# Contractions over 192 features in blocks of 128 and 64 rows, and row-maxima transposes behind a slot's products, in a fused Fourier, attention and mixture-of-experts block

## The chip, the core and the metric

The kernel runs on one core of a Trainium2 chip. The time is device microseconds of one execution; lower is better. Five engines work beside each other and meet at semaphores: TensorE (PE; PEld is its weight load), VectorE (DVE), ScalarE (ACT), GpSimd (POOL) and SyncE (SP), which only issues loads and stores. Before the change three timed runs gave 262.28, 266.18 and 266.4 us, a median of 266.18.

## What is computed

The input is x of shape (4, 192, 16, 16). Three layers follow one another; all arithmetic is f32 (TensorE takes an f32 product in two passes, which the profile shows as two instructions):

```python
x = fourier_mix(x) + x                       # fft2, 8 blocks of 24x24, relu, softshrink, irfft2
t = x as 4 x 256 tokens of 192 features
h = layernorm(t)                             # no scale, no shift
q, k, v = split(h @ w_qkv + b_qkv)           # 12 heads of 16 columns
t = t + softmax(q k^T * 16**-0.5) v @ w_proj + b_proj
h = layernorm(t)
probs = softmax(h @ w_gate + expert_bias); the top 2 of 16 experts, renormalised
t = t + shared(h) + sum over the two experts of p * expert(h)
# shared and each expert: (silu(h @ wg) * (h @ wu)) @ wd, 384 hidden columns
```

So 192 features are contracted four times over all tokens: for queries and keys, for values, for the router's logits, and for the shared expert's gate and up products.

## The kernel before

Each engine has its own program, written out by hand; the order in it is the order of execution, and `wait_ge` on a semaphore is where it waits for another engine. One semaphore counts one kind of event (`qk_done`, `smax_ready` and so on).

**How 192 features lie.** The normalised tokens are transposed by TensorE and copied by ScalarE (L524, L543) as two halves of 96 rows (CH = 96), k = 0 and 1. Row 96 of the second half is a row of ones, and the weights have their bias in that row, so that a bias is added by the product itself. Each contraction is then two products, of 96 and 97 rows; the tiles have 128 partitions, the rest is zero, and the products run over all 128. GpSimd fills the zeros and ones at the start (L413 to L424).

**Attention.** Queries and keys of four heads (a group, three per image, twelve in all) lie in one tile, each head in a strip of 32 rows with 16 in use. `project_qk(m)` (L1030) makes them for group m, four products of 256 columns into one PSUM bank, and ScalarE copies them out in one go (`queries_keys`, L530). `project_v(b)` (L1042) makes an image's values in bank 7, and ScalarE copies them (L538). A slot n is two heads; SPAN = 24 slots, six to an image, an even and an odd slot to a group. The softmax needs each row's maximum ahead of the exp:

- `pair_for_max(n)` (PE, L1055) makes the scores with queries as rows; `maxima(n)` (DVE, L710) reduces them to negated maxima.
- `maxima_rows(g)` (PE, L1067) transposes a group's maxima into bank 5; `shift_queries(g)` (DVE, L717) adds them to the queries, in a row that the keys meet with a one.
- `pair_scores(n)` (PE, L1082) makes the scores with keys as rows, already less the maximum; ScalarE takes the exp (L571).
- `attend` (PE, L1096) multiplies by the values, for a group, two slots later; `normalise` (DVE, L723 to L731) divides. `project_out(b)` (PE, L1110) follows when an image is done, and `add_attention` (DVE, L737) adds the result to the tokens.

The maxima run three slots ahead of the scores (LEAD = 3). The loop over slots on TensorE is, before the change:

```python
if n % 2 and n + 1 < SPAN:
    maxima_rows((n + 1) // 2)
for part in range(2):
    pair_scores(n, part)
for part in range(2 if n + LEAD < SPAN else 0):
    pair_for_max(n + LEAD, part)
if n % 2 == 0 and n:
    attend(n // 2 - 1)
```

then `project_out` at the third slot of an image, `project_v` at the fifth, and in odd slots `project_qk` three groups ahead, as long as there is one. VectorE's loop is: in odd slots the shift for the next group, the maxima of slot n + 3, and in even slots `normalise`. A pair of slots without `project_out` or `project_v` is called quiet below.

**Routing and experts.** After attention `tokens_for_experts` (PE, L1207) transposes the normalised tokens of an image. `gate_logits` (L1213) makes 16 logits for each tile of 128 tokens: first for six tiles, then, when the last image is there, for two. VectorE does the top 2 and the sorting of tokens from these, and GpSimd gathers them. `shared_gate_up(u)` (L1159) makes the shared expert's gate and up columns for half of the tokens and 128 hidden columns, six calls: u = 0 ahead of the logits, 1 and 2 beside the routing, 3 ahead of the loop over experts, 4 and 5 behind it. The loop over experts already splits 192 features into 128 and 64 rows (L1267 and L1274); the change leaves it as it is.

**Loads.** SP issues nearly all loads in one order. VectorE waits for the loads of the query, key and value weights (L665) and spreads them into strips (L669) ahead of its next work, the clipping of the Fourier layer (L675).

## Time and profile before

The profiled execution took 261.8 us; the times by runs are above.

| | before |
|---|---|
| time of the profiled execution | 261.8 us |
| span, first to last instruction | 259.5 us |
| TensorE busy (share of the span) | 233.8 us (90%) |
| VectorE, ScalarE, GpSimd busy | 149.5, 113.6, 64.1 us |
| TensorE's share of the chain that ended last | 79% |
| mean granted TensorE clock | 0.981 |

A row of the chain of waits gives the start, the length and the work: the engine, the tile written and the line. A row of the timeline gives start, length, engine, line, operation, what is written and read, how many instructions were merged, and in brackets how long the engine had been idle and what ended that. A product's end is modelled; the start of the next weight load tells better when a block of products ended.

### The profile page before, as it was taken

Reading aid. Unit: us, or ns where it says so; the run is one execution under the profiler, and the core shown is the slowest. Engines: PE = TensorE matmul, PEld = TensorE weight load, DVE = VectorE, ACT = ScalarE, POOL = GpSimd, SP = SyncE. Lnnn points to the kernel's source line nnn. Section 1 sums busy time; section 2 is a strip of 40 time slices with the busy share of each in tenths; the row PEclk is TensorE's granted clock in tenths of the full one; section 3 lists DMA queues with packets and bytes.
Section 4 is the critical chain, followed back from the end, with each engine's and each line's share of the span. In section 5 each row is a group of like instructions: output and inputs, shape, how many; then the busy total and the mean of one; then the engine's idle time right before and its main releaser. Section 6 shows DMA issues by size and latency. Waiting matters only on the chain.

```text
span 259.5 us, 5793 instructions
## 1 busy us (share of the span) xinstructions
PE 233.8 (90%) x2030; PEld 165.8 (64%) x2030; DVE 149.5 (58%) x331; ACT 113.6 (44%) x193; POOL 64.1 (25%) x68
## 2 busy tenths in 40 slices
PE   2999988799999999987698699999999999998982
PEld 2989866567677677663597478455555555644871
DVE  0228568476756666566534875565666665666183
ACT  0353145344424434436234022666575675665403
POOL 8600022000000000000510065265564465551100
PEclk9999999999999999999799899999999999999997
DMA  7999999874000000001820001112111111120343
GB/s 182 244 226 289 352 366 285 252 241 142 1 3 0 3 0 3 0 0 58 265 77 0 0 0 45 33 48 59 50 45 47 59 47 45 45 45 33 102 158 121
DMA packets 23815, 25.77 MB, mean 99 GB/s; under 512 B 4912, under 2 KB 22514, under 8 KB 23794
## 3 DMA queue, kind: packets, MB, share of 16 engines
q1 hardware_dynamic: 19666, 20.30, 27.0%
q0 software_dynamic: 2304, 4.72, 6.0%
q10 hardware_dynamic: 1824, 0.47, 1.0%
q8 instruction: 14, 0.23, 0.4%
q14 instruction: 7, 0.06, 0.1%
HBM read 22.03 MB, written 3.44 MB: 98 GB/s over the span
## 4 chain that ended last, share of the span: by engine, by line
PE 79%; DVE 11%; ACT 4%; issue 2%; DMA 2%; POOL 1%; DVEq 0%
PE grid L1267 10%; PE grid L1082 9%; PE bank L1295 8%; PE bank L1030 7%; PE grid L1274 6%; PE grid L1159 5%; PE bank L1110 4%; PE bank L1283 4%; PE bank L1096 3%; PE grid L947 3%; DVE main L710 2%; PE bank L1042 2%; PE bank L995 2%; PE grid L1055 2%; PE bank L961 2%
## 5 line engine op out<-in xcount | busy, mean ns | idle before, releaser
L710 DVE TENSOR_REDUCE main<-grid 128x4 f32<-128x1024 f32 x24 | 29.3, 1224 | 23.0 <-PE grid L1055 23.0
L886 DVE COPY main<-main 128x1152 f32 x41 | 31.6, 771 | 15.4 <-issue 13.5
L602 ACT ACTIVATE main<-down_all 128x576 f32 x42 | 28.5, 684 | 25.9 <-PE bank L1295 24.4
L571 ACT ACTIVATE main<-grid 128x1024 f32<-128x1024 f32 x24 | 24.4, 1023 | 30.0 <-PE grid L1082 30.0
L1267 PE MATMUL grid<-main 128*64 128x384 f32 x160 | 29.7, 488 | 0.2 <-DVE main L870 0.2
L451 POOL DMA_INDIRECT pair_rows<-main x19 | 20.6, 1084 | 28.8 <-DVE main L876 28.0
L1082 PE MATMUL grid<-main 32*128 32x256 f32 x192 | 26.6, 400 | 1.2 <-ACT main L571 1.2
L1055 PE MATMUL grid<-main 32*128 32x256 f32 x192 | 26.2, 400 | 0.8 <-ACT main L530 0.8
L443 POOL DMA_INDIRECT main<-xhat_rows,main x21 | 22.7, 1081 | 16.5 <-PE bank L1255 13.4
L433 POOL DMA_DIRECT2D xhat_rows<-main x8 | 4.5, 575 | 89.4 <-DVE main L699 89.4
L1295 PEld LDWEIGHTS bank<-main 128*64 128x64 f32 x228 | 16.1, 136 | 12.3 <-ACT main L602 8.3
L1030 PE MATMUL bank<-main 128*128 128x256 f32 x96 | 23.5, 389 | 0.0
L1295 PE MATMUL bank<-main 128*64 128x192 f32 x228 | 22.7, 333 | 0.1
L1082 PEld LDWEIGHTS grid<-main 32*128 32x128 f32 x192 | 16.3, 184 | 7.2 <-issue 5.5
L1030 PEld LDWEIGHTS bank<-main 128*128 128x128 f32 x96 | 17.3, 190 | 4.9 <-issue 3.0
L870 DVE TENSOR_TENSOR main<-main,grid 128x384 f32<-128x384 f32 x20 | 11.1, 555 | 14.5 <-ACT main L608 5.9
L1159 PE MATMUL grid<-main,shared_gu 128*128 128x256 f32 x80 | 18.2, 382 | 0.9 <-issue 0.9
L1267 PEld LDWEIGHTS grid<-main 128*64 128x64 f32 x160 | 12.6, 137 | 7.9 <-issue 4.5
L1274 PE MATMUL grid<-main 64*64 64x384 f32 x160 | 17.5, 508 | 0.0
L1159 PEld LDWEIGHTS grid<-main,shared_gu 128*128 128x128 f32 x80 | 14.9, 190 | 3.1 <-issue 1.3
L1055 PEld LDWEIGHTS grid<-main 32*128 32x128 f32 x192 | 15.9, 184 | 1.4 <-ACT main L530 1.2
L1096 PE MATMUL bank<-main 128*32 128x256 f32 x192 | 12.8, 385 | 1.9 <-ACT main L571 1.9
(162 smaller groups left out, 352.5 us busy)
## 6 DMA issues: line engine op xcount, KB each, us to landing
down_all<-wd SPq DMA_DIRECT2D x16, 288.0 KB, 5.3
main<-wg SPq DMA_DIRECT2D x16, 192.0 KB, 3.0
main<-wu SPq DMA_DIRECT2D x16, 192.0 KB, 3.0
main<-wg SPq DMA_DIRECT2D x16, 96.0 KB, 3.1
main<-wu SPq DMA_DIRECT2D x16, 96.0 KB, 3.1
main<-pair_rows SPq DMA_DIRECT2D x8, 192.0 KB, 3.7
main<-x SPq DMA_DIRECT2D x1, 768.0 KB, 7.3
xhat_rows<-main POOLq DMA_DIRECT2D x8, 96.0 KB, 2.8
```

Source lines behind the costliest of these rows:

```text
L443: pool.indirect_dma_start(xg[:, t % 2, :], None, xhat_rows, bass.IndirectOffsetOnAxis(ap=slot_token[:, t:t + 1].bitcast(U32), axis=0)).the ...
L571: act.activation(probs[:, quad % 2, 2 * (n % 2):2 * (n % 2) + 2, :, :].rearrange("p h k n -> p h (k n)"), grid[:, score_banks(n), :], ACT. ...
L602: act.activation(w_dn[:, p, h, :], dn_e(expert(t, h)), ACT.Copy).then_inc(S["w_dn_ready"], 1)
L710: vec.tensor_reduce(negmax[:, g % QUADS, :, col:col + 33:32].rearrange("p q h -> p h q"), grid[:, max_banks(n), :].rearrange("p h (q n) -> ...
L886: vec.tensor_copy(w_gu[:, p, h, :], gu_e(expert(t, h))).then_inc(S["w_gu_ready"], 1)
L1030: last = mm(qk_bank(m)[:, part * N:part * N + N], wqkv[:, k, cols], xT[:, b, k, :], start=(k == 0), stop=(k == 1))
L1055: last = mm(grid[:, max_banks(n).start + h, qh * N:qh * N + N], qk_sb[rows, g % (2 * QUADS), 0, 128 * qh:128 * qh + 128], qk_sb[rows, g % ...
L1082: last = mm(grid[:, score_banks(n).start + h, kh * N:kh * N + N], qk_sb[rows, g % (2 * QUADS), 1, 128 * kh:128 * kh + 128], q_shifted[rows ...
L1159: last = mm(bank[shared_banks(u)[m]][:, b * N:(b + 1) * N], shared_gu[:, k * 2 * FF + m * FF + 128 * f:k * 2 * FF + m * FF + 128 * f + 128 ...
L1267: mm(bank[2 * m + p][HALF * h:HALF * h + HALF, 0:FF], xgT[:, p, m, HALF * h:HALF * h + HALF], w_gu[:, p, h, m * FF:(m + 1) * FF], start=Tr ...
L1274: last = mm(bank[2 * m + p][HALF * h:HALF * h + HALF, 0:FF], xgT[rows, p, 1 - m, HALF * h:HALF * h + HALF], w_gu[rows, p, h, 2 * FF:], sta ...
L1295: last = mm(bank[6][HALF * h:HALF * h + HALF, 0:C], hiddenT[:, 128 * f + HALF * h:128 * f + HALF * h + HALF], w_dn[:, p, h, f * C:(f + 1) ...
```

## The change

A contraction over 192 features is now three pieces: the first 128 features of one product with all rows, the last 128 of the other product with all rows (128 features from 64 on), and two tails of 64 rows, one in the upper and one in the lower half of the partitions. The transposed tokens are held twice over for this: tile 0 has features 0 to 127, tile 1 has features 64 to 191. Query tails lie on rows 64 to 127, key tails on rows 0 to 63; gate and up are paired in the same way, and the two halves of an image's values. The two products of a pair go to different PSUM banks.

There is no row of ones any more. Query and key biases are added by ScalarE in the copy out of PSUM, which is now two copies, one each; the value bias is multiplied once by the output weights (`out_bias`, three products) and added to `b_proj`; the router's bias comes in by a product with one row. The biases are loaded by eight loads with one element per row and group. Fewer tiles have to be zeroed.

`maxima_rows` now stands behind `pair_scores` and `pair_for_max` of its slot, and on VectorE `add_attention` stands at the head of its slot. Several waits change with the banks: keys go to bank 7 (bank 6 for groups 1 and 2), the second half of the values to bank 4.

The core of the diff:

```diff
             def project_qk(m):
                 b, g = m // QUADS, m % QUADS
+                cols = slice(128 * g, 128 * g + 128)
+                dst = (query_bank(m), key_bank(m))
...
-                if m < 2:
-                    pe.wait_ge(S["xT_ready"], m + 1)
-                else:
-                    pe.wait_ge(S["xT_ready"], b + 1)
-                    pe.wait_ge(S["qk_ready"], 1 if m == 2 else m)
+                pe.wait_ge(S["xT_ready"], max(b + 1, 2))
+                if m == 0:
+                    pe.wait_ge(S["img_ready"], 4)
+                elif m == 2:
+                    pe.wait_ge(S["xT_ready"], 3)
+                elif m > 2:
+                    pe.wait_ge(S["qk_ready"], 2 * m)
+                    pe.wait_ge(S["v_ready"], 2 * ((m + 1) // QUADS))
+                if m > QUADS + 1 and m % QUADS == 1:
+                    pe.wait_ge(S["attn_ready"], m // QUADS - 1)
                 for part in range(2):
-                    cols = slice(part * QK // 2 + 128 * g, part * QK // 2 + 128 * g + 128)
-                    for k in range(2):
-                        last = mm(qk_bank(m)[:, part * N:part * N + N], wqkv[:, k, cols], xT[:, b, k, :], start=(k == 0), stop=(k == 1))
+                    mm(dst[part], w_qk[:, part, cols], xT[:, b, part, :], start=True, stop=False)
+                for part in range(2):
+                    rows = slice(64 - 64 * part, 128 - 64 * part)
+                    last = mm(dst[part], w_qk[rows, 2, cols], xT[rows, b, 1 - part, :], start=False, stop=True)
...
             for n in range(SPAN):
                 b, u = n // UNITS, n % UNITS
-                if n % 2 and n + 1 < SPAN:
-                    maxima_rows((n + 1) // 2)
                 for part in range(2):
                     pair_scores(n, part)
                 for part in range(2 if n + LEAD < SPAN else 0):
                     pair_for_max(n + LEAD, part)
+                if n % 2 and n + 1 < SPAN:
+                    maxima_rows((n + 1) // 2)
...
             def gate_logits(tiles):
+                mm(bank[4][:, tiles.start * E:tiles.stop * E].rearrange("p (t e) -> p t e", e=E), one_row[:, :],
+                   wgate[0:1, 1, :].unsqueeze(1).broadcast_to([1, len(tiles), E]), start=True, stop=False, skip_group_check=True)
                 for t in tiles:
-                    for k in range(2):
-                        last = mm(bank[4][:, t * E:(t + 1) * E], x2T[:, t // 2, k, 128 * (t % 2):128 * (t % 2) + 128],
-                                  wgate[:, k, :], start=(k == 0), stop=(k == 1))
+                    n = slice(128 * (t % 2), 128 * (t % 2) + 128)
+                    mm(bank[4][:, t * E:(t + 1) * E], x2T[:, 0, t // 2, n], wgate[:, 0, :], start=False, stop=False, skip_group_check=True)
+                    last = mm(bank[4][:, t * E:(t + 1) * E], x2T[64:128, 1, t // 2, n], wgate[64:128, 1, :], start=False, stop=True, skip_group_check=True)
...
             def queries_keys(m):
...
-                act.activation(qk_sb[:, m % (2 * QUADS)], qk_bank(m)[:, :].rearrange("p (m n) -> p m n", m=2), ACT.Copy).then_inc(S["qk_ready"], 1)
+                for part, src in enumerate((query_bank(m), key_bank(m))):
+                    j = part * QUADS + m % QUADS
+                    act.activation(qk_sb[:, m % (2 * QUADS), part], src, ACT.Identity, bias=qk_bias[:, j:j + 1]).then_inc(S["qk_ready"], 1)
...
+            def out_bias():
+
+                pe.wait_ge(S["v_bias_ready"], 1)
+                pe.wait_ge(S["ld_attn"], 9 * 16)
+                for j in range(QUADS):
+                    last = mm(bank[3][:, 0:C], v_bias_rows[:, j, :], wproj[:, j, :], start=(j == 0), stop=(j == QUADS - 1))
+                last.then_inc(S["v_bias_done"], 1)
```

**The order on TensorE in a quiet pair,** between `attend` of the even slot and the projection of the odd one. Before (L1096 attend, L1067 transposes of the maxima, L1082 scores, L1055 products for the maxima, L1030 projection):

```order
L1096 MATMUL bank6<-main 32x256 [waits norm_ready,exp_ready]
L1096 MATMUL bank6<-main 32x256 x7
L1067 MATMUL bank5<-cf,main 128x128 [waits shift_ready,smax_ready]
L1067 MATMUL bank5<-cf,main 128x128
L1082 MATMUL grid<-main 128x256 [waits exp_ready,shift_ready]
L1082 MATMUL grid<-main 128x256 x3
L1055 MATMUL grid<-main 128x256 [waits smax_ready,qk_ready]
L1055 MATMUL grid<-main 128x256 x3
L1030 MATMUL bank4<-main 128x256 [waits qk_ready,xT_ready]
L1030 MATMUL bank4<-main 128x256 x3
```

The same place after the change (L1140 attend, L1126 scores, L1101 products for the maxima, L1111 transposes, L1065 products of 128 rows and L1068 tails of the projection):

```order
L1140 MATMUL bank6<-main 32x256 [waits norm_ready,exp_ready]
L1140 MATMUL bank6<-main 32x256 x7
L1126 MATMUL grid<-main 128x256 [waits exp_ready,shift_ready]
L1126 MATMUL grid<-main 128x256 x3
L1101 MATMUL grid<-main 128x256 [waits smax_ready,qk_ready]
L1101 MATMUL grid<-main 128x256 x3
L1111 MATMUL bank5<-cf,main 128x128 [waits shift_ready,smax_ready]
L1111 MATMUL bank5<-cf,main 128x128
L1065 MATMUL bank4<-main 128x256 [waits v_ready,qk_ready,xT_ready]
L1065 MATMUL bank7<-main 128x256
L1068 MATMUL bank4<-main 128x256
L1068 MATMUL bank7<-main 128x256
```

The transposes moved from ahead of the scores to between the maximum products and the projection, and the projection's four products now go to two banks, the last two as tails.

**The order on TensorE at the first logits.** Before, from the third image's transposes (L1207) over the shared expert (L1159) to the logits (L1213):

```order
L1207 MATMUL grid<-cf,main 96x128 [waits x2T_ready,xhat2_ready]
L1207 MATMUL grid<-cf,main 96x128 x3
L1159 MATMUL grid<-main,shared_gu 128x256 [waits x2T_ready]
L1159 MATMUL grid<-main,shared_gu 128x256 x7
L1213 MATMUL bank4<-wgate,main 128x16 [waits x2T_ready]
L1213 MATMUL bank4<-wgate,main 128x16 x11
```

After, from the shared expert (L1204 products of 128 rows, L1208 tails) to the first three of six tiles (L1258 the one-row product of the bias, L1262 128 rows, L1263 the tail):

```order
L1204 MATMUL grid<-main,shared_gu 128x512 [waits x2T_ready]
L1204 MATMUL grid<-main,shared_gu 128x512
L1208 MATMUL grid<-main,shared_gu 128x512 x2
L1258 MATMUL bank4<-wgate,one_row 128x96 [waits x2T_ready]
L1262 MATMUL bank4<-wgate,main 128x16
L1263 MATMUL bank4<-wgate,main 128x16
L1262 MATMUL bank4<-wgate,main 128x16
L1263 MATMUL bank4<-wgate,main 128x16
```

The shared expert's eight products became four of twice the columns, and the logits' products of 128 rows now alternate with tails of 64 rows.

**The order on SP at the attention weights.** Before, from the residual input to the first output weights:

```order
L352 DMA main<-x 128x2x768
L356 DMA main<-w_qkv 96x2x384 [waits w_zeroed]
L357 DMA main<-b_qkv 1x384
L358 DMA main<-w_qkv 96x2x192
L359 DMA main<-b_qkv 1x192
L361 DMA main<-w_proj 16x3x192 x4
```

After, the end of the weights and the beginning of the biases (the last two rows come four times over):

```order
L372 DMA main<-w_qkv 128x192
L373 DMA main<-w_qkv 128x192
L374 DMA main<-w_qkv 64x192
L375 DMA main<-w_qkv 64x192
L379 DMA qk_bias<-b_qkv 16x6x1 [waits w_zeroed]
L381 DMA v_bias<-b_qkv 16x3x1
```

Two loads of weights became eight, and two of biases became eight with one element each to a row and group.

## Rows read from the trace of the kernel before

**Rows 1.** The page, part 2: granted TensorE clock in 40 slices of the span.
```profile
PEclk9999999999999999999799899999999999999997
```

**Rows 2.** Chain of waits, attention (start us, length us, what).
```profile
90.33 1.92 PE bank L1030 x8
92.25 0.41 PE grid L1082 x2
...
93.34 1.00 PE bank L1096 x16
...
99.72 0.41 PE grid L1082 x2
...
106.54 0.41 PE grid L1082 x2
...
113.24 1.00 PE bank L1096 x16
...
122.25 1.10 PE bank L1096 x16
```

**Rows 3.** Timeline of a quiet pair (start us, length us, engine, line, operation).
```profile
86.25 0.48 PE L1082 MATMUL grid<-main 32*128 32x256 f32 x2
...
87.43 1.02 ACT L571 ACTIVATE main<-grid 128x1024 f32<-128x1024 f32 x1 [0.48 <-PE grid L1082]
87.52 1.23 DVE L710 TENSOR_REDUCE main<-grid 128x4 f32<-128x1024 f32 x1 [1.79 <-PE grid L1055]
...
88.80 0.20 PEld L1067 LDWEIGHTS bank<-cf,main 128*128 128x128 f32 x2 [0.88 <-DVE main L710]
...
89.17 0.19 PEld L1082 LDWEIGHTS grid<-main 32*128 32x128 f32 x2 [0.17 <-issue]
...
89.85 0.42 DVE L731 TENSOR_TENSOR main<-bank,main 128x256 f32<-128x256 f32 x1
...
90.19 0.41 DVE L717 TENSOR_TENSOR main<-bank,main 128x256 f32<-128x256 f32 x1
...
90.52 1.21 DVE L710 TENSOR_REDUCE main<-grid 128x4 f32<-128x1024 f32 x1
```

**Rows 4.** Timeline, weight loads of TensorE in the loop over experts.
```profile
173.20 0.21 PEld L1274 LDWEIGHTS grid<-main 64*64 64x64 f32 x8 [0.17 <-issue]
174.00 0.85 PEld L1295 LDWEIGHTS bank<-main 128*64 128x64 f32 x12 [0.60 <-issue]
```

**Rows 5.** Chain of waits, shared expert and logits ahead of the routing.
```profile
131.15 3.46 PE grid L1159 x16
134.61 2.58 PE bank L1213 x24
...
138.34 1.08 PE bank L1213 x8
```

**Rows 6.** Chain of waits, shared expert ahead of and behind the expert loop.
```profile
153.16 3.55 PE grid L1159 x16
...
240.25 7.19 PE grid L1159 x32
```

**Rows 7.** Chain of waits, the start of attention.
```profile
40.63 1.26 PE grid L1055 x16
...
42.90 1.73 PE bank L1030 x8
...
47.40 0.41 PE grid L1082 x2
```

**Rows 8.** Timeline, ScalarE's copies of the third and fourth transposed image.
```profile
42.50 1.08 ACT L524 ACTIVATE main<-bank 96x512 f32<-96x512 f32 x2 [1.43 <-PE bank L1014]
```

**Rows 9.** Timeline, the loads of the attention weights and VectorE behind them.
```profile
9.53 0.31 SPq L359 DMA_DIRECT2D main<-b_qkv  x1
...
16.81 0.76 DVE L669 TENSOR_SCALAR main<-main 96x192 f32<-96x192 f32 x4 [0.66 <-DMA main<-b_qkv]
...
20.44 0.56 DVE L675 TENSOR_SCALAR main<-grid 80x384 f32<-80x384 f32 x1 [2.86 <-PE grid L975]
```

More of the change, by code:

```diff
@@ L746, in _ @@
                     add_input(3)
+                    dve.wait_ge(S["v_bias_done"], 1)
+                    dve.wait_ge(S["ld_attn"], 9 * 16)
+                    vec.tensor_tensor(bproj_all[:, :], bank[3][:, 0:C], bproj, ALU.add).then_inc(S["out_bias_ready"], 1)
             for n in range(2):
@@ L752, in _ @@
                 b, u = n // UNITS, n % UNITS
+                if u == 3 and b:
+                    add_attention(b - 1)
                 if n % 2 and n + 1 < SPAN:
@@ L1013, in xhat_T @@
                     for h in range(2):
[L1014 removed]
+                        last = tr(bank[4 + b][:, 256 * k + 128 * h:256 * k + 128 * h + 128], xhat[:, 2 * b + h, k * (C - 128):k * (C - 128) + 128], ident)
                 last.then_inc(S["xT_done"], 1)
@@ L1033, in project_v @@
             def project_v(b):
-                if b == 0:
-                    pe.wait_ge(S["xT_ready"], B)
-                elif b == 1:
-                    pe.wait_ge(S["v_ready"], 1)
-                else:
+                pe.wait_ge(S["xT_ready"], B)
+                pe.wait_ge(S["qk_ready"], 6 * b + 6 if b == 0 else 6 * b + 4)
+                if b >= 2:
                     pe.wait_ge(S["attn_ready"], b - 1)
                 for h in range(2):
-                    for k in range(2):
-                        last = mm(bank[7][:, h * C:(h + 1) * C], xT[:, b, k, 128 * h:128 * h + 128], wqkv[:, k, QK:WQ], start=(k == 0), stop=(k == 1))
+                    mm(value_bank(h), xT[:, b, h, 128 * h:128 * h + 128], w_v[:, h, :], start=True, stop=False)
@@ L1043, in project_v @@
+                for h in range(2):
+                    rows = slice(64 - 64 * h, 128 - 64 * h)
+                    last = mm(value_bank(h), xT[rows, b, 1 - h, 128 * h:128 * h + 128], w_v[rows, 2, :], start=False, stop=True)
                 last.then_inc(S["v_done"], 1)
+            def out_bias():
[4 more added lines that the diff above has]
+                last.then_inc(S["v_bias_done"], 1)
@@ L1155, in shared_gate_up @@
                 half, f = u // FC, u % FC
+                cols = slice(128 * f, 128 * f + 128)
                 for m in range(2):
-                    for b in range(2):
-                        for k in range(2):
-                            last = mm(bank[shared_banks(u)[m]][:, b * N:(b + 1) * N],
-                                      shared_gu[:, k * 2 * FF + m * FF + 128 * f:k * 2 * FF + m * FF + 128 * f + 128],
-                                      x2T[:, 2 * half + b, k, :], start=(k == 0), stop=(k == 1))
-                    last.then_inc(S["su_done" if m else "sg_done"], 1)
+                    mm(bank[shared_banks(u)[m]][:, :], shared_gu[:, m * FF + 128 * f:m * FF + 128 * f + 128],
+                       x2T[:, m, 2 * half:2 * half + 2, :], start=True, stop=False)
+                for m in range(2):
+                    rows = slice(64 - 64 * m, 128 - 64 * m)
+                    mm(bank[shared_banks(u)[m]][:, :], shared_gu[rows, 2 * FF + 128 * f:2 * FF + 128 * f + 128],
+                       x2T[rows, 1 - m, 2 * half:2 * half + 2, :], start=False, stop=True).then_inc(S["su_done" if m else "sg_done"], 1)
             def shared_down(u):
```

146 lines of the change are left out of this document (84 added, 62 removed).

## The prediction

> **What bounds the kernel now.** I read the chain of waits first, then the timeline of one pair of slots, then the loads at the start. The profiled execution took 261.8 us, 259.5 of it span. In attention the chain is almost unbroken TensorE work [rows 2], the routing of tokens is TensorE until its last logits [rows 5], and the shared expert stands on the chain whole [rows 6]. TensorE's granted clock is at its full level (2.4 GHz) nearly throughout; two slices of 6.5 us stand at 0.7 and 0.8, behind the last slots and in the routing [rows 1]. The reader is to see two things: every piece of TensorE work on the chain is worth its full length, and in the slot pairs TensorE waits once, for VectorE's maxima (87.52, 1.23 us, then the transposes at 88.80) [rows 3].
>
> **Prices.** A pass (half of one f32 product) over 256 columns takes 3.46/16 = 0.216 us [rows 5]. `project_qk` is 8 passes, 1.73 us, but takes 1.92 from its start to the next block [rows 2]: 0.19 goes where the products change from 32-row strips to all 128 rows and back. So a stretch of another row shape costs 0.19 over its passes. The expert loop's 64-row tail shows the rest: four 64x64 pieces, eight passes over 384 columns (0.32 each by the same pace), in 173.20 to 174.00 = 0.80 us [rows 4]. That is two rounds plus 0.15; one after another they would need 2.6. So I let the two 64-row pieces of the change run side by side, as a stretch of their own shape. The Trainium skill, page "TensorEngine Tiling (Array Packing)", section "Tiling Modes", says that "Changing tiling mode (not just tile) drains the TensorE". The 0.19 us agrees, and this rule speaks against the change; without it the shared expert alone would gain 1.5 us more.
>
> **Part by part.**
> - `project_qk`: 8 passes become 4 full and 2 rounds of tails: 4x0.216+0.19 + 2x0.216+0.19 = 1.68, 0.24 less. `project_v` (192 columns, 0.162 a pass): 1.49 to 1.35, 0.14 less.
> - Shared gate and up: 16 passes (3.46) become 4+2 passes over 512 columns, 6x0.432 + 2x0.19 = 2.97: 0.49 less. Four of its six calls stand on the chain (131.15, 153.16, and 32 passes at 240.25) [rows 5, 6]: **-2.0**. The other two lie beside VectorE's routing work and give nothing.
> - Gate logits: before, 4 passes of 0.108 a tile of 128 tokens (24 in 2.58) [rows 5]. Now each tile is two passes with 128 rows, then two with 64, alternating: 16 short stretches. Their price is between nothing for the change (2x0.108 = 0.22) and the lone pair of transposes, 88.80 to 89.17 = 0.37 [rows 3]. I take 0.33, because those stream 128 columns and these 16. A tile is then 0.66 instead of 0.43: 8 x 0.23 = 1.8, and two one-row products for the bias at about 0.35 make **+2.5** (bounds 0.2 and 3.3). Nothing hides it: the later logits wait for this work, and routing for them.
> - Attention pairs, the move of the transposes. I count from the scores at 86.25 [rows 3]. Before: maxima 1.27 to 2.50, transposes 2.55, the odd slot's scores and maximum products 2.92, projection about 4.0, next pair 5.93 (the chain's 92.25 lies 0.07 behind the timeline's start of that block). After: the even slot's exp ends at 87.43+1.02, so the odd scores go at 2.2; the maximum products still need the maxima, 2.55 to 3.65; the transposes go at 3.65. VectorE now adds the shift ahead of its next maxima, and must wait for the transposes: its normalisation ends at 89.85+0.42, 4.0, the transposes at about 4.1. So shift 4.1 to 4.5, maxima 4.45 to 5.68 (0.33 between starts as in 90.19 and 90.52). The next maximum products go at 5.75. TensorE, with its shorter projection, is ready at 3.65+0.22+1.68 = 5.55 and waits. A quiet pair gains 0.18, not the 0.37 of the transposes plus the 0.24 of the projection: the wait for the maxima is exchanged for one behind the shift.
> - The other pairs are 7.47 (92.25 to 99.72, with `project_out`) and 6.82 (to 106.54, with `project_v`) [rows 2]. They lose 0.24 and 0.38 of work, but the same order (transposes, 0.48, shift, maxima: 2.09 after the maximum products) outlasts the 1.90 of TensorE by 0.19: gains 0.05 and 0.18. From 47.40 to 106.54 there are four quiet pairs, two and three of the others (23.7+14.9+20.5 = 59.1, as seen): 4x0.18+2x0.05+3x0.18 = **-1.4**.
> - The last six slots have no projection. There the shift stands bare between the transposes and the next scores, in slots 19 and 21, which were covered by the slot's own scores. Following the same steps, the attend at 113.24 comes 0.2 later and the last one, 122.25, 0.6 later [rows 2]: **+0.6** (bounds 0 and 0.9).
> - Before the loop: `project_qk(2)` now writes bank 6 and must wait until ScalarE has copied the third transposed block out of it. That copy begins at 42.50 and takes 0.54 [rows 8], where the projection stood right behind the transposes at 42.90 [rows 7]. Two copies for queries and keys and three bias products ahead of the first transposes add 0.3 before it. With the shorter projections the slots (47.40) start about **+0.5** later (0 to 0.9).
> - Queries and keys now get two copies on ScalarE, values too; ScalarE is idle between exps (87.43 to 88.45 of a 5.9 us pair) [rows 3], so these cost nothing in the loop. The new waits of `project_qk` on copies, values and attention are met one slot earlier.
> - Loads: SP issues 16 where it issued 4 before VectorE may spread the weights. Before, the last was issued at 9.53 and VectorE went on at 16.81; its next work waits for TensorE until 20.44 [rows 9]. Twelve more issues of 0.31 or more put the last at 14 to 15. The queue was 7 us behind then, but drains the same bytes; I expect landing at 18 to 19.5, and 1.2 us of spreading fits ahead of 20.44, with about 1 us more slack before TensorE needs the clipped values. Cost 0. What is issued behind (output, shared and expert weights) moves by some 6 us and is needed from 30 us on.
>
> **Sum.** +0.5 - 1.4 + 0.6 + 2.5 - 2.0 = +0.2: 262.0 for an execution like the profiled one. Two of the three timed runs stand 4 us above the third and above the profile, so the median, 266.2, is 4.4 above the profiled execution; nothing in the change addresses that, and the same sum on the median gives **266.4 us**.
>
> **Rivals.**
> - *Changes of shape are free* (weights are brought in ahead). For it: passes of one shape follow without a gap. Against it: the 0.19. Then logits cost +0.4, shared expert -3.4, attention no more than above, since VectorE's order holds it, start 0.4 less: -4.2 in all, 257.6, or 262.0 on the median. Chance 0.17.
> - *The 64-row pieces of a pair do not overlap* (slower). No row shows 64 rows by 128 columns; four quadrants of 64x64 do overlap [rows 4]. If one follows the other: shared 4x0.86 = 3.4, pairs 9x0.24 = 2.2 after the waits are used up, values 1.0, start 0.9: +7.5, 269.5 or 273.9. It decides once the tail of a projection takes about 1.05 instead of 0.62. Chance 0.08.
> - *The biases land late.* The eight loads of biases are 576 pieces of 4 bytes. The Trainium skill, "DMA: Bandwidth & Descriptors", section "Rules for kernel authors", says that a non-contiguous last dimension becomes one descriptor per element; no run here shows its price. VectorE waits for all sixteen ahead of the clipping, so each us of landing after 20.3 moves everything: +1 to +3, 263 to 265 or 267 to 269.5. Chance 0.10.
> - *Sizes off*: the logits at their upper price, or a stretch at the clock's lower level (1.2 GHz) in the sparser logits: +1 to +2.5. Chance 0.10.
>
> **Chances.** The forecast, within 2.5 us either way, has 0.55, and its own range is 264 to 269. The range 259.5 to 270.5 takes in the free changes, late biases and the case that the median falls among the lower runs, and leaves out most of the serial case: 8 in 10. Two per cent (5.3 us) is about what a measurement of this kernel tells from no change. Faster by that: a third of the first rival (0.06) and medians that fall in different groups (0.06), 0.12. Slower: the serial case 0.07, the late or dear ends 0.03, the groups 0.04: 0.14. The rest, 0.74, is no change.
>
> **What would show it.** In the profile after: a projection from its first weights to the next scores at 1.7 us (1.3: free; 2.1: serial); shared gate and up at 3.0; first logits about 4.2 instead of 2.58; quiet pairs of 5.75 with TensorE's wait between projection and maximum products; slots starting near 48; no wait of TensorE before 31 us. The prediction is wrong if pairs fall below 5.5, or if clipping starts after 21.5.

## The result, and the profile after

| | time, median of 10 runs | profiled execution | its span | its mean granted clock |
|---|---|---|---|---|
| before | 263.11 us (261.8 to 266.4) | 261.8 us | 259.5 us | 0.981 |
| after | 267.4 us (264.92 to 268.87) | 268.58 us | 266.8 us | 0.954 |

The ratio is 1.016, 95% interval 1.012 to 1.020: the change makes the kernel 1.6% slower, and the upper end of the interval touches the 2% under which the prediction spoke of no change. The forecast was +0.2 us; measured are +4.3. That the predicted 266.4 is only 1.0 off is luck: seven more runs of the kernel before put its median 3.1 us below that of the first three, which nearly makes up for the 4.1 us that the forecast of the change was short.

The page's clock row, to be read against [rows 1]:

```profile
PEclk9999999999999999999775777999999999999999
```

Before the change two slices behind attention fell short; now six in a row do. The same in stretches (start:end us, length, busy us of PE, PEld, DVE, ACT and POOL, each with its instruction count, granted clock, DMA share, GB/s):

```profile
130.00:136.00 6.00, 6.00 (x31) 3.78 (x29) 2.23 (x8) 2.38 (x4) 1.07 (x2) 1.00 0.25 91
136.00:140.00 4.00, 4.00 (x18) 3.71 (x18) 0.00 (x0) 0.00 (x0) 0.00 (x0) 0.55 0.01 2
...
144.00:150.00 6.00, 6.00 (x12) 1.92 (x12) 4.90 (x36) 2.19 (x3) 0.00 (x0) 0.50 0.00 0
...
157.00:164.00 7.00, 6.19 (x25) 2.27 (x26) 2.95 (x11) 1.21 (x2) 2.95 (x3) 0.52 0.11 28
```

A granted clock of 0.50 is 1.2 GHz. By the clock's records in the trace, TensorE is at that level three times between attention and the expert loop: from 126.15 to 129.57, much as before the change (126.56 to 129.97), from 136.39 to 150.05 and from 156.87 to 163.70. Before, the only other such stretch was from 147.04 to 150.45. Here is what stands on the chain of waits there (start us, length us, what), the answer to [rows 5, 6]. L1204 and L1208 are the whole and the 64-row products of the shared gate and up, L1258 the one-row product of the bias, L1262 and L1263 a tile's products over 128 and over 64 rows:

```profile
131.42 1.72 PE grid L1204 x4
133.14 1.06 PE grid L1208 x4
134.20 0.39 PE bank L1258 x2
134.59 0.32 PE bank L1262 x2
...
136.54 0.54 PE bank L1262 x2
...
139.22 0.54 PE bank L1263 x2
...
141.49 0.63 PE bank L1258 x2
...
144.27 3.71 PE grid L1204 x4
147.98 2.01 PE grid L1208 x4
149.99 0.60 PE bank L1224 x8
...
158.40 3.60 PE grid L1204 x4
162.00 1.92 PE grid L1208 x4
```

At 2.4 GHz a shared call takes 2.78 us (1.72 + 1.06) where it took 3.46, and a stretch of two passes in the logits takes 0.32 to 0.33. From 136.54 a stretch takes 0.54. The logits, first to last, take 10.07 us (134.20 to 144.27) against 4.81 before [rows 5]. The next shared call takes 5.72 and now holds up the counts at 149.99; before, such a call lay hidden there. The call ahead of the expert loop takes 5.52 against 3.55 [rows 6].

Attention and its start, from the chain and the timeline, against [rows 2, 7, 8]:

```profile
4.86 6.68 PE grid L975 x64
...
42.59 0.60 ACT main L545
43.33 1.10 PE bank L1065 x4
44.43 0.63 PE bank L1068 x4
...
47.87 0.41 PE grid L1126 x2
...
106.04 0.41 PE grid L1126 x2
...
109.96 0.39 PE bank L1111 x2
110.37 0.43 DVE main L742
110.84 1.13 PE grid L1126 x8
...
122.82 1.10 PE bank L1140 x16
```

The projection waits for ScalarE's copy as predicted, and the slots start at 47.87 (before 47.40). How much of that is the change shows when it is counted from the end of TensorE's first block of products (L975; before the change L947, 4.86 to 11.74), since that block takes from 5.5 to 7.0 us in the profiles of this document: 36.3 us here, 35.7 before, and as much in the profiles below (36.3 to 36.6 with the change's code, 35.7 without). The 18 slots up to 106.04 take 58.17 us (before 59.14); the last six, to the last attend at 122.82, take 16.78 (before 15.71). At 109.96 to 110.84 transposes, VectorE's shift and the next scores follow one another with nothing beside them.

The loads, from the timeline, against [rows 9]:

```profile
17.20 0.43 SPq L381 DMA_DIRECT2D v_bias<-b_qkv  x1
...
18.79 1.00 DVE L692 TENSOR_SCALAR main<-main 128x192 f32<-128x192 f32 x4 [2.83 <-DMA v_bias<-b_qkv]
...
20.24 0.55 DVE L700 TENSOR_SCALAR main<-grid 80x384 f32<-80x384 f32 x1
```

VectorE waits 2.83 us for the last bias, and is still at the clipping 0.2 us earlier than before (20.44).

**Where the time went**, by the chains of the two profiled executions (spans 259.5 and 266.8): start of the slots +0.5; slots to the last attend +0.1; from there to the first logits -1.0 (12.36 to 11.38: the shared call, and the output projection at 1.2 GHz for a shorter part of its length); logits +5.3; from the last logits to the shared call ahead of the loop +0.4 (13.74 to 14.13); that call +2.0; to the last two shared calls +0.6; those two -1.2 (7.19 to 6.03); the end +0.6. The sum is the whole +7.3. This profile of after is one of its longer runs, that of before its shortest.

The spread goes with the clock. At a mean granted clock of 0.964 two runs of before took 264.26 and 264.32 us and one of after 264.92: +0.6, near the forecast. But 13 of 25 runs of before in one comparison stood at 0.975 to 0.98 (261.75 to 263.32 us), and no run of after above 0.964, six of ten at 0.954 (266.59 to 268.87). The other ten of those 25, at 0.956 or 0.957 (265.78 to 266.76 us), count as slow and are left out of the ratios, as is the changed kernel's at 0.934 (272.62 us). So the question was why the change brings the clock down so much more often, and how much of the 4.3 us is that.

### The profile page after: what moved, and what is told of

Same layout as the page of the kernel before. It is cut to its first block, busy times and chain, and to the rows that moved or that the text cites. A ratio compares the mean times of both kernels' runs of the same rounds, so it can differ in the third digit from the quotient of the medians.

```text
span 266.8 us, 5764 instructions
## 1 busy us (share of the span) xinstructions
PE 242.2 (91%) x1992; PEld 156.5 (59%) x1992; DVE 150.7 (56%) x334; ACT 117.0 (44%) x209; POOL 59.8 (22%) x67
## 3 DMA queue, kind: packets, MB, share of 16 engines
q1 hardware_dynamic: 20894, 20.44, 27.8%
## 4 chain that ended last, share of the span: by engine, by line
PE 84%; DVE 6%; ACT 3%; issue 2%; DMA 1%; POOL 1%; ACTq 0%; DVEq 0%
PE grid L1315 9%; PE bank L1343 8%; PE grid L1126 8%; PE grid L1322 6%; PE grid L1101 5%; PE grid L1204 5%; PE bank L1140 5%; PE bank L1155 3%; PE bank L1065 3%; PE bank L1331 3%; PE bank L1023 3%; PE grid L1208 3%; PE grid L975 3%; PE bank L1068 2%; PE bank L1111 2%
## 5 line engine op out<-in xcount | busy, mean ns | idle before, releaser
L1126 PE MATMUL grid<-main 32*128 32x256 f32 x192 | 27.2, 400 | 2.1 <-ACT main L595 1.1
L472 POOL DMA_INDIRECT pair_rows<-main x19 | 21.6, 1138 | 29.6 <-DVE main L904 24.3
L1101 PE MATMUL grid<-main 32*128 32x256 f32 x192 | 26.2, 398 | 1.1 <-ACT main L553 1.1
L464 POOL DMA_INDIRECT main<-xhat_rows,main x21 | 22.1, 1053 | 17.8 <-PE bank L1303 13.2
L1126 PEld LDWEIGHTS grid<-main 32*128 32x128 f32 x192 | 16.5, 184 | 9.9 <-issue 8.1
L1101 PEld LDWEIGHTS grid<-main 32*128 32x128 f32 x192 | 17.1, 184 | 2.1 <-ACT main L553 1.5
L553 ACT ACTIVATE main<-bank,qk_bias 128x256 f32<-128x256 f32 x24 | 9.9, 470 | 11.1 <-PE bank L1068 11.1
L1204 PE MATMUL grid<-main,shared_gu 128*128 128x512 f32 x20 | 13.4, 805 | 1.1 <-issue 1.1
L1140 PE MATMUL bank<-main 128*32 128x256 f32 x192 | 12.8, 385 | 1.3 <-ACT main L595 1.3
L1065 PE MATMUL bank<-main 128*128 128x256 f32 x48 | 12.7, 386 | 0.4 <-ACT main L545 0.3
L1331 PEld LDWEIGHTS bank<-cf,main 128*128 128x128 f32 x57 | 5.9, 141 | 11.4 <-issue 10.2
```

The costliest lines, as they stand in the source:

```text
L464: pool.indirect_dma_start(xg[:, t % 2, :], None, xhat_rows, bass.IndirectOffsetOnAxis(ap=slot_token[:, t:t + 1].bitcast(U32), axis=0)).the ...
L1101: last = mm(grid[:, max_banks(n).start + h, qh * N:qh * N + N], qk_sb[rows, g % (2 * QUADS), 0, 128 * qh:128 * qh + 128], qk_sb[rows, g % ...
L1126: last = mm(grid[:, score_banks(n).start + h, kh * N:kh * N + N], qk_sb[rows, g % (2 * QUADS), 1, 128 * kh:128 * kh + 128], q_shifted[rows ...
L1140: last = mm(bank[6][32 * h:32 * h + 32, 0:N], v_sb[:, b % 2, kh, QUAD * j + h, :], probs[:, s, h, kh, :], start=(kh == 0), stop=(kh == 1))
L1204: mm(bank[shared_banks(u)[m]][:, :], shared_gu[:, m * FF + 128 * f:m * FF + 128 * f + 128], x2T[:, m, 2 * half:2 * half + 2, :], start=Tru ...
```

## The experiments

Ratios are to the kernel before, with 95% intervals; 1% is 2.6 us. A profile is that of one run, so what differs between two profiles need not differ between the kernels.

**The logits over whole rows.** The second product of a tile uses all 128 rows, with zero weights in rows 0 to 63:

```diff
-last = mm(bank[4][:, t * E:(t + 1) * E], x2T[64:128, 1, t // 2, n], wgate[64:128, 1, :], ...)
+last = mm(bank[4][:, t * E:(t + 1) * E], x2T[:, 1, t // 2, n], wgate[:, 1, :], ...)
```

> Only the gate logits differ from the changed kernel: the second product of a tile contracts over all 128 rows, with zero weights in rows 0 to 63, so 16 products of one shape follow each other after the one-row product of the bias. Theory A (clock): the 16 alternating stretches thinned TensorE's work until the granted clock fell to 1.2 GHz at 136.39 us, and the shared expert behind them was run at that level too. Then the clock stays at 2.4 GHz through the first logits and the shared call behind them; a tile takes 0.43 us as before the change, the logits end near 139.6 to 140.0 instead of 144.27, that shared call takes 2.78 instead of 5.7, and the whole is 4.5 to 7.5 us shorter than the changed kernel: 260 to 263. Theory B (stretches alone): the shapes cost 0.11 a stretch, but the clock would have fallen in the routing anyway, as it did before the change at 147.04. Then 16 x 0.11 = 1.8 us come back, the shared call still takes over 5 us, and the time is 265 to 266.

Measured: ratio 1.005 (1.001 to 1.009), profiled run 263.9 us. Its chain of waits (L1260 the bias, L1264 and L1265 a tile's two products):

```profile
134.93 0.33 PE bank L1264 x2
135.25 0.22 PE bank L1265 x2
...
138.88 0.63 PE bank L1260 x2
...
140.47 0.43 PE bank L1264 x2
```

A stretch of two passes is 0.22 again, so the alternation costs 0.105 a stretch. But the clock still falls, behind the first call: the second runs at 0.43 a product, and the shared call behind it takes 4.84 us by its first and last product. Neither theory holds whole. The clock falls at the logits in either form (1.2 GHz from 138.10 to 144.93 here, from 136.39 to 150.05 with the alternation); in these two profiles it falls earlier with the alternation and stays down twice as long.

**The logits in two groups**, all whole products, then all tails:

```diff
 for t in tiles:
     mm(dst, x2T[:, 0, b, n], wgate[:, 0, :], ...)
+for t in tiles:
     last = mm(dst, x2T[64:128, 1, b, n], wgate[64:128, 1, :], ...)
```

> Only the order inside the gate logits differs from the changed kernel: all products over 128 rows first, then all the 64-row tails, so there are 2 stretches in a call where there were 12 or 4. The work is the same. If the price lies in the changes of shape and in the clock that they bring down (theory A): 24 passes of 0.108 and two stretches, some 3.1 us for the first call and 1.2 for the second, clock at 2.4 GHz, time as with whole rows, 260 to 263. If it lies in the 64-row products themselves (they keep half of the array idle, and the clock falls for that, or they are slow alone): the tails take 0.2 us or more each even in a row, the clock still falls ahead of the shared call, and the time stays within 1.5 us of the changed kernel, 266 to 268.5.

Measured: ratio 1.010 (1.004 to 1.016), profiled run 264.75 us, and its chain:

```profile
135.27 1.44 PE bank L1263 x12
136.71 1.44 PE bank L1266 x12
```

Twelve passes over 128 rows and twelve over 64 take the same 1.44 us, 0.12 each, against 0.16 when they alternate: 64 rows are not slow, the changes are. The clock falls behind the call (138.47 to 145.29), as with whole rows. By its ratio the kernel lies between the other two, its interval touching both, and its median of 266.8 us is what the second theory gave; the total decides nothing.

**The transposes back ahead of the scores.**

```diff
+if n % 2 and n + 1 < SPAN:
+    maxima_rows((n + 1) // 2)
 for part in range(2):
     pair_scores(n, part)
 ...
-if n % 2 and n + 1 < SPAN:
-    maxima_rows((n + 1) // 2)
```

> Only the place of the transposes of the row maxima differs from the changed kernel: they stand ahead of an odd slot's scores again, as before the change, in all odd slots. Theory C: the move gives nothing, since VectorE's shift and maxima behind the transposes become the bound; with the transposes back, a pair of slots is TensorE's work and one wait for the maxima, so each of the nine pairs is 0.24 shorter than before the change (quiet pairs 5.69, against 5.78 with the move and 5.93 before) and the last six slots get their 0.6 back: 1.3 to 2.2 us faster than the changed kernel, 265 to 266. Rival D: the move is what brings the shorter pairs, by covering the wait for the maxima; without it the quiet pair goes back to 5.93 and above, and the time is 0.5 to 1.5 us slower than the changed kernel, 268 to 269.

Measured: ratio 1.010 (1.007 to 1.014), 1.5 us below the changed kernel: theory C. The quiet pair takes 5.70 us (85.00 to 90.70 on its chain), the 18 slots 57.15 (47.41 to 104.56), the last six 15.71 as before the change:

```profile
47.41 0.41 PE grid L1126 x2
...
85.00 0.41 PE grid L1126 x2
...
90.70 0.41 PE grid L1126 x2
...
104.56 0.41 PE grid L1126 x2
...
120.27 1.10 PE bank L1140 x16
```

So the move costs 1.0 us in the loop and 1.1 in the last slots. The timeline of its quiet pair shows how, L1126 being scores, L1101 maximum products, L1111 transposes:

```profile
84.93 0.48 PE L1126 MATMUL grid<-main 32*128 32x256 f32 x2
...
84.95 0.48 PE L1101 MATMUL grid<-main 32*128 32x256 f32 x2
...
87.48 0.44 PE L1111 MATMUL bank<-cf,main 128*128 128x128 f32 x2 [0.40 <-DVE main L735]
```

Scores and maximum products start 0.02 us apart here and run side by side in their 32-row strips: all of a slot's take 1.09 us. In the changed kernel, against [rows 3]:

```profile
86.01 0.48 PE L1126 MATMUL grid<-main 32*128 32x256 f32 x2
...
86.32 0.48 PE L1101 MATMUL grid<-main 32*128 32x256 f32 x2
...
87.49 1.23 DVE L735 TENSOR_REDUCE main<-grid 128x4 f32<-128x1024 f32 x1 [1.32 <-PE grid L1101]
...
88.38 0.70 PE L1126 MATMUL grid<-main 32*128 32x256 f32 x4
...
88.86 0.48 PE L1101 MATMUL grid<-main 32*128 32x256 f32 x2
...
90.40 0.42 DVE L742 TENSOR_TENSOR main<-bank,main 128x256 f32<-128x256 f32 x1 [0.15 <-PE bank L1111]
...
91.79 0.48 PE L1126 MATMUL grid<-main 32*128 32x256 f32 x2
```

The maximum products wait for VectorE's maxima and start 0.31 and 0.48 behind the scores. The two slots' blocks then take 1.37 (86.08 to 87.45) and 1.54 us (88.45 to 89.99), each the delay and the 1.06 us from the start of the maximum products to the next work: 0.73 more, for the 0.40 of wait that the move removes and 0.26 that transposes and projection save by standing together.

**Only the last odd slots back.**

```diff
-if n % 2 and n + 1 < SPAN:
+if n % 2 and n < 18 and n + 1 < SPAN:
     maxima_rows((n + 1) // 2)
```

with its counterpart for n of 18 and more ahead of the scores.

> As the changed kernel, but in the last odd slots that have no projection (19 and 21) the transposes stand ahead of the scores again; the slots up to 17 are as in the changed kernel. Theory C: there the shift stood bare between the transposes and the next scores. Then the last attend, at 122.82 with the change, comes 0.4 to 0.9 earlier against the same slot's start, and the time is about 0.6 shorter, 266.8. Rival: those slots are bound by ScalarE's exps, and nothing moves (under 0.2).

Measured in its profile, the only run of this kernel: the last six slots take 15.92 us against 16.78.

```profile
105.54 0.41 PE grid L1127 x2
...
121.46 1.10 PE bank L1141 x16
```

Theory C: 0.86 comes back where the shift had stood bare.

**Three edits together**: the order back, whole-row logits, and the bias of all tiles in one product behind the last attend.

```diff
 attend(3 * B - 1)
+mm(bank[4][:, 0:NT * E]..., one_row[:, :], gate_bias[:, :]..., start=True, stop=False, ...)
```

> The changed kernel with three edits: the transposes of the row maxima ahead of an odd slot's scores again (the quiet pairs took 5.70 us so, against 5.78 with the move and 5.93 before the change), the gate logits over whole 128-row products, and the bias of all eight tiles as one one-row product right behind the last attend, where TensorE waits 2.5 us for VectorE. Theory: the two gains add up, since they lie in different stretches: 2.1 us in attention, and in the routing 1.9 to 2.9 for the logits (ends at 137.3 for the first call) and 0.4 to 1.0 for the two bias products; 260 to 261.5, against 263.3 of the kernel before. Rival: the shorter work leaves TensorE idle for longer in the routing, its clock stays at 1.2 GHz for longer, and the gain is given back there: 262.5 to 264.

Measured: ratio 0.994 (0.990 to 0.997), median 261.6: faster than both kernels. But the clock took part of it: in its profile 1.2 GHz stands from 123.53 to 130.35, 137.18 to 144.01 and 154.25 to 157.66, and the shared call ahead of the loop takes 2.60 + 1.92 us:

```profile
153.36 2.60 PE grid L1206 x4
155.96 1.92 PE grid L1210 x4
```

**Fillers.** Products whose results nothing reads, in gaps of TensorE:

```diff
+def filler(dst, products):
+    for _ in range(products):
+        mm(dst, ident, ident, start=True, stop=True, ...)
 ...
+if n in (19, 23): filler(bank[4][:, 128:256], 4)
 attend(3 * B - 1)
+filler(bank[4][:, 128:256], 8)
 tokens_for_experts(B - 1)
+filler(bank[5][:, 256:384], 2)
 shared_gate_up(1)
+filler(bank[5][:, 256:384], 5)
 pe.wait_ge(S["ended_ready"], 1)
 mm(bank[4][0:1, 448:512], ones[0:E, 0:1], ended[0:E, :], start=True, stop=True)
+pe.wait_ge(S["hid_s_ready"], 1)
+filler(bank[1][:, 0:128], 10)
```

> As the kernel with the three edits, plus products whose results nothing reads, in five places where TensorE waits for other engines behind the 19th slot: four products of 128 columns in slots 19 and 23, eight behind the last attend, two ahead of the last logits, five ahead of the counts and ten ahead of the slots' tokens (0.22 us each at 2.4 GHz). Theory: the granted clock falls because TensorE's work is thin there; with the gaps filled it stays at 2.4 GHz from 120 to 160 us, the output projection takes 2.2 us instead of 3.2 to 4.0, the shared calls on the chain 2.8 instead of 4.6 to 5.7, and the time falls by 2 to 4 us against the same kernel without fillers: 257 to 259. Rival: the clock falls all the same, or the fillers hold up the work behind them: no change, or 1 to 2 us slower.

Measured: ratio 0.981 (0.974 to 0.987), median 257.8, 1.3% below the same kernel without fillers: the theory in amount, and in place but for one stretch. The output projection behind attention takes 1.95 us instead of 3.79, the call ahead of the loop 2.87 instead of 4.52. The stretch at 1.2 GHz that stays, from 133.97 to 140.79, takes in the last logits and the shared call ahead of the counts.

> The changed kernel as it is, with its alternating 64-row logits, plus the same products into the gaps of TensorE. Theory A (the clock is what the time went to): with the clock held at 2.4 GHz the logits take 0.33 a stretch throughout, 4.4 us instead of 5.6 for the first call and 2.0 instead of 2.8 for the second, the shared calls behind them 2.8 instead of 5.7 each: 4 to 6 us shorter, 262 to 264, about the kernel before. Rival: the alternating stretches themselves bring the clock down, whatever stands around them: it is at 1.2 GHz from the middle of the first logits again, and the time stays above 266.

Measured: ratio 1.002 (0.998 to 1.005), 1.4% below the changed kernel. The total is what theory A gave, the place in part what the rival gave. The clock in stretches:

```profile
124.00:130.00 6.00, 5.44 (x35) 4.50 (x34) 3.77 (x14) 1.77 (x3) 3.43 (x6) 1.00 0.87 283
...
134.00:140.00 6.00, 6.00 (x26) 5.46 (x25) 0.00 (x0) 0.60 (x1) 0.00 (x0) 0.50 0.00 0
140.00:147.00 7.00, 7.00 (x16) 3.41 (x16) 4.28 (x33) 2.19 (x3) 0.00 (x0) 0.50 0.00 0
```

With the gaps ahead of them filled, the alternating logits still bring the clock down in their middle; the first call takes 5.62 us from its first weight load, as without fillers. What the fillers give back is in the transposes and the output projection behind attention (1.97 and 2.58 us to 1.23 and 1.95) and in the call ahead of the loop (5.52 to about 2.9); the counts come 1.3 us later behind the logits. Of the 4.0 us between the two profiles 0.9 is a sooner start of the slots, on which the fillers have no bearing.

> The kernel before the change, plus the same products into the gaps of TensorE. Theory: the two stretches of 1.2 GHz that its profile shows (126.56 to 129.97 and 147.04 to 150.45 us) go, and with them 1.2 us of the output projection behind attention and up to 1.9 of a shared call; the spread of its times (261.8 to 266.4) narrows, since runs with a lower mean clock are the long ones: 259.5 to 261.5. Rival: its clock and time stay as they are, 261.8 to 266.4 with the same spread.

Measured: ratio 0.998 (0.994 to 1.002): nothing that can be told. The output projection gains 1.3 us (3.24 to 1.95) and the spread narrows (261.1 to 263.6, without fillers 261.2 to 267.4 in the same comparison), but the clock falls in the last logits instead (136.42 to 143.24), and five of the fillers stand behind a shared call that now takes 6.05 us: the counts come 7.2 us after the logits, before 5.0. Of the theory the spread was right; a gain shows in the absence of long runs (medians of all runs 262.4 and 264.2 us), not in the ratio.

So by the ratios the same fillers give the kernel before nothing that can be told and the changed one 1.4%. Between the two filled kernels the change costs 0.4% (1.0 us; the two intervals are 0.4% either way, so this cannot be told from nothing) instead of 1.6%. Most of the loss goes with the fillers, and with it the time at 1.2 GHz between attention and the expert loop: in the profiles it goes from 23.9 to 13.7 us in the changed kernel, and is 6.8 in the kernel before with and without them.

**Without the five fillers ahead of the counts.**

> As the kernel with three edits and fillers, without the five filler products between the shared call and the counts. There the counts started 6.9 us behind the last logits (135.17 to 142.05) with the fillers, and 5.0 without any (139.60 to 144.60): the shared call ran at 1.2 GHz (5.77 us), ended at 140.78, and the fillers stood behind it, in the way of the counts. Theory: the counts start right behind the shared call, 5.7 to 5.9 us behind the logits, and the time falls by 1.1, to 256.7. Rival: those five products are what brought the clock back to 2.4 GHz at 140.79; without them it stays down and the next shared call takes 4 to 5 us instead of 3.0: 258 to 260.

Measured: ratio 0.982 (0.978 to 0.986), median 257.4: no difference from the kernel with them that can be told. In its profile the counts do come 5.0 us behind the logits and the clock came back at 139.00 without those five, which contradicts the rival; the 1.1 us of the theory does not show in the times.

**The logits of the change in that kernel.**

> As the kernel with fillers but without the five ahead of the counts, and with the gate logits of the change again: alternating stretches of 128 and 64 rows and a one-row product in each call. This prices the logits where the rest of the clock is held. In the profile of the changed kernel with fillers they took 5.62 and 2.78 us, against 2.85 and 1.58 for whole rows with the bias product moved away, and the clock stayed at 1.2 GHz through the shared call and the counts behind them. Theory: 2.8 + 1.2 = 4.0 us slower than the kernel with whole rows, 260.5 to 261.5. Rival (stretches alone, 16 x 0.11 + 0.7 for the bias): 2.5 slower, 259 to 259.5.

Measured: ratio 0.997 (0.993 to 1.000), 1.4% or 3.8 us above the kernel with whole rows (by the medians 262.2 and 257.4, 4.8): what the theory gave; the rival's 2.5 lies at the edge of what the two intervals allow (2.4 to 5.2). The first logits call takes 5.59 us, the second 2.78, the shared call behind them 5.72 again, at 1.2 GHz from 133.24 to 146.89.

All fourteen profiles say the same of the clock. The first stretch at 1.2 GHz that begins in the logits or behind them lasts 10.2 or 13.7 us in the five kernels with alternating logits, whatever else differs between them, and 3.4 or 6.8 us in the nine others.

**The shared expert in whole blocks**, as before the change, with zero weights in the unused half:

```diff
-mm(bank[...][:, :], shared_gu[rows, 2 * FF + 128 * f:2 * FF + 128 * f + 128], x2T[rows, 1 - m, ...], ...)
+mm(bank[...][:, :], shared_tail[:, m * FF + 128 * f:m * FF + 128 * f + 128], x2T[:, 1 - m, ...], ...)
```

> The kernel with three edits and no fillers (261.6 us), with the shared expert's products over whole 128-row blocks as before the change: the 64 features left over are contracted over 128 rows with zero weights in the others, so a call has 8 passes over 512 columns, 3.46 us at 2.4 GHz, instead of 4 and two rounds of tails, 2.78. Theory E (the shorter call gives its gain back to the clock in the routing): without the split TensorE is busier between 140 and 155 us and its clock stays up more, as before the change, where the calls took 3.7, 5.41 and 3.7 against 5.24, 3.04 and 4.67 here. Then only the calls at full clock behind attention and at the end lose, 0.68 and 1.15, less what the clock gives back in the routing, about 1: 261.5 to 262.8. Rival F (the split is worth its full length everywhere on the chain): 4 x 0.68 = 2.7 slower, 264.3.

Measured: ratio 1.000 (0.995 to 1.005), against 0.994 with the split: 1.6 us slower, between E and F, and the intervals overlap. Its profiled run (260.4 us, the second shortest of seven, where that of the kernel with the split is the second longest of twelve) does show the mechanism of E: only one stretch at 1.2 GHz is left in the routing (145.30 to 148.71), and the call ahead of the loop is shorter with more work in it than the split one above, 3.53 against 4.52:

```profile
151.43 1.81 PE grid L1208 x4
153.24 1.72 PE grid L1211 x4
```

> The same whole blocks in the shared expert, with the fillers of the last kernel but one (without the five ahead of the counts). With the clock held by the fillers the split should be worth what it is at 2.4 GHz: 0.68 for the call behind attention, 0.68 for the one ahead of the expert loop, 1.15 for the two at the end, and 1.0 or more for the call ahead of the counts, which runs at 1.2 GHz and reaches past the routing work of VectorE: 2.5 to 4 us slower than the same kernel with the split, 259.2 to 260.7. Rival: under 1.5 slower, if the calls are hidden in part by VectorE's routing work.

Measured: ratio 0.987 (0.984 to 0.991), against 0.982 with the split: 1.3 us slower (1.9 by the medians), below the theory's 2.5 to 4; by the ratio it is the rival's amount. The split is worth about 1.5 us with or without fillers. At the end the reason is plain: the last two calls are 1.1 us longer, but the time from their start to the last output transposes only 0.6 (15.4 against 14.9), since VectorE's mixing fills the difference. How much of the rest the clock takes stays open: with intervals this wide E is seen in one profile and not shown in the times.

## Why the prediction was right or wrong

**Right: loads, start, tails side by side.** The biases land at 18.8, within the range given, and cost nothing in this profile, though their last issue came at 17.20 and not at 14 to 15. The slack is all but used up: in the profile of the changed kernel with fillers, where the first block of products is 1.1 us shorter, TensorE waits 0.17 us for the clipping behind them. The slots start 0.47 us later, about 0.65 when counted from the end of that block, for +0.5. Four passes of 64-row tails take 0.63 us, so they overlap; the serial rival, which decided from 1.05, is dead.

**Right at 2.4 GHz: the price of a changed shape.** 0.33 a stretch was taken for the logits, 0.32 to 0.33 measured until 136.5. At that level the two calls would take 0.39 + 12 x 0.325 = 4.3 (forecast 4.2) and 0.39 + 4 x 0.325 = 1.7 us, +2.3 together, for +2.5. Shared gate and up measured 2.78, for 2.97. The Trainium skill, "TensorEngine Tiling (Array Packing)", section "Tiling Modes", which has TensorE drained at a change of tiling mode, agrees with the 0.105 a stretch that whole rows gave back. The rival of free changes falls with this price. (Its own sum was off: a start 0.4 less than +0.5 leaves +0.1, not -0.4, so its parts make -3.7 and not -4.2.)

**Half right: attention.** The quiet pair was put at 5.75 and measured 5.78; the loop was put at -1.4 and gave -1.0; the last six slots at +0.6 (at most 0.9) and cost +1.1. The cause was named, maximum products that wait behind the shift, but its form was not: they lose their place beside the scores, in both slots of a pair. And the step looked at the move and the shorter projection as one edit. Apart, the shorter projections are worth -2.0 in the loop and the move +1.0 there and +1.1 behind it; that the move was the part to leave out could have been read from the same steps.

**Wrong: the clock.** The failed step is the one in which every term behind attention was priced at full clock: "TensorE's granted clock is at its full level (2.4 GHz) nearly throughout; two slices of 6.5 us stand at 0.7 and 0.8". Those two slices lay where the change took work out and put thin work in. From it came "Four of its six calls stand on the chain [...]: -2.0. The other two lie beside VectorE's routing work and give nothing." Measured: -0.7, +2.0 and -1.2 for the four, and one of the other two came onto the chain. The logits' +2.5 became +5.3, beyond their upper bound of 3.3. The rival *Sizes off* had this mechanism, in the right place, with a chance of 0.10 and a price of +1 to +2.5; it was a price for the logits alone, not for the shared calls that run behind them. Undone one at a time, the alternation gives back 1.1% (2.9 us, of which 16 x 0.105 = 1.7 are the stretches) and the move 0.6% (1.5 us), about the 4.3 us together. That the shortened shared calls bring the clock down too is seen in one profile only and stays open.

**Not of the change: the base.** The first three runs of before had a median of 266.2; ten have 263.1. The forecast on the median carried 3 us that no step of it explains, and it is they that bring the forecast near the measured time.

## What to carry to other kernels

Where a stretch of the profile shows TensorE at its lower clock already, work that is taken out of it, or cut into short products of changing row shape, can be worth less than its time at the full clock (the split of the shared calls gave about 1.5 us, where four calls on the chain at 0.68 make 2.7): the granted clock of the stretches behind has to be in the sum, with the work that runs in them. Group products of one row shape, or fill the rows with zeros where the columns are few. Wherever a move and a shortening arrive in one change, price them apart: here undoing one, whole-row logits with their bias in one product, and fillers in TensorE's gaps gave 1.8% (1.4 to 2.2) over the kernel before, where the change as it was made lost 1.6%.

## What the runs showed of the hardware

- The clock can fall in work without a gap. In the changed kernel TensorE was busy, by the profile's modelled ends, for 6.00 of 6.00 us from 130 to 136, at 2.4 GHz, and at 136.39 the clock went to 1.2 GHz in the middle of the alternating logits; with the gaps ahead filled it did so at 134.02. The Trainium skill, "TensorE: Matmul & The Clock Gate", section "HAM oscillation — how this bites in real kernels", tells of waits for DMA between bursts of products. The slow output projection follows a wait as well, of 2.5 us for VectorE; the fall in the logits follows none.
- Products that nobody reads can pay: 28 to 33 of 128 columns in the gaps gave 1.2 to 1.3% on the kernel with three edits, 1.4% on the changed kernel, and nothing that the ratio tells on the kernel before.
- Products in different 32-row strips run side by side, and a late start of one kind is not made up: a slot's scores and maximum products take 1.09 us started 0.02 apart, 1.37 and 1.54 when the second kind starts 0.31 and 0.48 later.
- Eight loads of 576 four-byte pieces in all landed by 18.79, 1.2 us after the end of the last issue (17.20 to 17.63).
